# A causal mask by matmul, replaced by a copy, a selection in place and an exponential in place

### What is the reference?

```python
fg_mat = cs[:, :, None] - cs[:, None, :]
mask = jnp.tril(jnp.ones((Slen, Slen), dtype=bool))
log_fg_mat = jnp.where(mask, fg_mat, -jnp.inf)
log_D = log_fg_mat + ig[:, None, :]
max_log_D = jnp.max(log_D, axis=-1, keepdims=True)
D_mat = jnp.exp(log_D - max_log_D)
qk = jnp.einsum('hsd,htd->hst', qh, kh) / np.sqrt(DH)
C = qk * D_mat
normalizer = jnp.maximum(jnp.abs(C.sum(axis=-1, keepdims=True)), jnp.exp(-max_log_D))
h = jnp.einsum('hst,htd->hsd', C / (normalizer + EPS), vh)
...
x = x + (out @ Wo + bo)
h2 = _rmsnorm(x, gamma2)
gate = jax.nn.softmax(h2 @ Wg + bg, axis=-1)
combined = jnp.einsum('btd,edf,bte->btf', h2, We, gate)
return x + combined
```

### What was edited?

The mask's matmul, its mask tile and its identity are dropped. ScalarE copies the exponent from PSUM to `decay` (`arg_out`), GpSimd sets what the mask excludes to a large number in place with an affine selection (`sel`), and ScalarE takes the exponential in place (`exp`). The score products wait for the copy. The constants on GpSimd wait for the first normalized rows, the first loads of x go ahead of those of the context, half of a memset on VectorE becomes a piece of its own (`zero`), and the orders of all engines are new.

```diff
-PE_ORDER = [("X3", 4), ("oT", 3), ("X4", 4), ("past", 1), ("wo", 3), ("pv1", 1), ("X5", 4), ("X6", 4), ("X7", 4),
-            ("h2T", 3), ("sc_a", 2), ("sc_b", 2), ("gate", 3), ("arg0", 0), ("pt_a", 2), ("state", 0), ("lgT", 3),
-            ("qk0", 0), ("pt_b", 2), ("val_a", 2), ("val_b", 2), ("X0", 3), ("hT", 1), ("X1", 3), ("arg1", 0),
-            ("down", 1), ("q", 1), ("kv", 1), ("pv0", 0), ("X2", 3), ("qk1", 0)]
+PE_ORDER = [("qk0", 1), ("sc_a", 3), ("sc_b", 3), ("gate", 4), ("arg1", 1), ("pt_a", 3), ("state", 1), ("X0", 4),
+            ("pt_b", 3), ("val_a", 3), ("val_b", 3), ("lgT", 4), ("hT", 2), ("pv0", 1), ("qk1", 1), ("X1", 4),
+            ("down", 2), ("past", 1), ("q", 2), ("kv", 2), ("pv1", 1), ("X2", 4), ("X3", 4), ("oT", 3), ("wo", 3),
+            ("X4", 4), ("X5", 4), ("arg0", 0), ("X6", 4), ("X7", 4), ("h2T", 3)]
...
-ACT_ORDER = [("oT_hi", 3), ("past_out", 1), ("pv_out1", 1), ("h2", 3), ("h2_hi", 3), ("soft_a", 2), ("lg_t", 3),
-             ("exp0", 0), ("pt_hi_a", 2), ("soft_b", 2), ("pt_hi_b", 2), ("hT_hi", 1), ("lg_exp", 3), ("dt_hi", 1),
-             ("q_hi", 1), ("kv_hi", 1), ("exp1", 0), ("pv_out0", 0)]
+ACT_ORDER = [("h2_hi", 4), ("exp0", 1), ("soft_a", 3), ("pt_hi_a", 3), ("soft_b", 3), ("lg_t", 4), ("pt_hi_b", 3),
+             ("arg_out1", 1), ("hT_hi", 2), ("lg_exp", 4), ("pv_out0", 1), ("exp1", 1), ("dt_hi", 2), ("past_out", 1),
+             ("q_hi", 2), ("kv_hi", 2), ("pv_out1", 1), ("oT_hi", 3), ("arg_out0", 0), ("h2", 3)]
...
-POOL_ORDER = [("off", 1), ("rms", 3), ("rs_a", 1), ("keys", 0), ("en", 0), ("rs_b", 1), ("y", 1)]
+POOL_ORDER = [("en", 1), ("rs_a", 2), ("sel0", 1), ("keys", 1), ("rs_b", 2), ("sel1", 1), ("off", 1), ("y", 2),
+              ("rms", 3)]
...
-POOL_HEAD = [("start", 0), ("rstd", 0), ("rstd", 1), ("consts", 0), ("rstd", 2), ("row_a", 0), ("rstd", 3),
...
+POOL_HEAD = [("start", 0), ("rstd", 0), ("consts", 0), ("rstd", 1), ("rstd", 2), ("rstd", 3), ("row_a", 0), ("en", 0),
+             ("sel0", 0), ("keys", 0), ("sel1", 0), ("w_lo", 0), ("off", 0), ("en", 1), ("rs_a", 0), ("sel0", 1),
+             ("keys", 1), ("rs_b", 0), ("sel1", 1), ("row_a", 1), ("we_lo", 0), ("we_lo", 1)]
...
-SP_ORDER = [("qkv", 2), ("rows", 1), ("vals", 0), ("x", 0), ("out", 4), ("o", 2)]
-SP_HEAD = [("start", 0), ("gates", 0), ("weights", 0), ("rows0", 0), ("we", 0), ("vals", 0), ("bias", 0), ("x", 0),
-           ("rows", 0), ("vals", 1), ("gates", 1)]
+SP_ORDER = [("qkv", 2), ("vals", 1), ("rows", 0), ("out", 4), ("x", 0), ("o", 2)]
+SP_HEAD = [("start", 0), ("gates", 0), ("weights", 0), ("rows0", 0), ("we", 0), ("gates", 1), ("bias", 0)]
...
-LAST_LAG = 4
+LAST_LAG = 5
...
                 for b in range(2):
                     sp.dma_start(x_all[:, b], tok(x[b])).then_inc(xin[b], 16)
+                for b in range(2):
                     sp.dma_start(c_all[:, b], tok(ctx_in[b])).then_inc(cin[b], 16)
                 sp.wait_ge(consts, 1)
                 load_vals(0)
...
             def more_consts():
-                for buf, v in ((ident_bf, 0.0), (ones3, 1.0), (a_rows, 1.0)):
+                pool.wait_ge(p_xn, 1)
+                for buf, v in ((ones3, 1.0), (a_rows, 1.0)):
                     made(pool.memset(buf[:, :], v))
-                for buf, v in ((mask4, 0.0), (block_mask, 1.0)):
+                for buf, v in ((block_mask, 1.0),):
                     made(pool.memset(buf[:, :, :], v))
                 for k in range(3):
                     pool.wait_ge(const_chain, n)
                     made(pool.affine_select(out=m_rows[0:SLOPE, :, :], in_=m_rows[0:SLOPE, :, :],
                                             compare_op=ALU.not_equal, fill=-1.0, base=-k,
                                             pattern=[[-3, NH], [0, S]], channel_multiplier=1))
-                for m, fill in ((ident_bf, 1.0),):
-                    made(pool.affine_select(out=m[:, :], in_=m[:, :], compare_op=ALU.not_equal, fill=fill,
-                                            base=0, pattern=[[-1, P]], channel_multiplier=1))
-                made(pool.affine_select(out=mask4[:, :, :], in_=mask4[:, :, :], compare_op=ALU.is_ge, fill=MASK,
-                                        base=0, pattern=[[0, 2 * NC], [1, P]], channel_multiplier=-1))
                 made(pool.affine_select(out=block_mask[:, :, :], in_=block_mask[:, :, :], compare_op=ALU.is_ge,
                                         fill=0.0, base=0, pattern=[[-DH, HH], [0, VW]], channel_multiplier=1))
                 pool.wait_ge(const_chain, n)
...
                                        wg_b[:, 0, :].unsqueeze(2).to_broadcast([P, NH, DH]), ALU.mult)\
                         .then_inc(kw_ready, 1)
                     done(kw_ready, b + 1 if b < 2 else 0)
+                if piece in ("sel0", "sel1"):
+
+
+                    p = int(piece[-1])
+                    for i in range(2):
+                        pool.wait_ge(arg_copied, HH * b + 2 * p + i + 1)
+                        pool.affine_select(out=decay[:, i, :].rearrange("p (n s) -> p n s", s=P),
+                                           in_=decay[:, i, :].rearrange("p (n s) -> p n s", s=P),
+                                           compare_op=ALU.is_ge, fill=MASK, base=0, pattern=[[0, 2 * NC], [1, P]],
+                                           channel_multiplier=-1).then_inc(masked, 1)
+                    done(masked, HH * b + 2 * p + 2 if b < 2 else 0)
                 if piece == "off":
...
                     for j in range(NJ):
                         act.wait_ge(kv_done, NJ * b + j + 1)
                         act.activation(kv_part(j, 0), (w0, w1)[j][:, :], ACT.Copy).then_inc(kv_hi, 1)
-                if piece in ("exp0", "exp1"):
+                if piece in ("arg_out0", "arg_out1"):
                     p = int(piece[-1])
                     wait(act, c_ready, HH * b + 2 * p)
                     for i in range(2):
                         act.wait_ge(mb_ready, HH * b + 2 * p + i + 1)
-                        act.activation(decay[:, i, :], bank_pair[i][:, :], ACT.Exp, scale=-1.0).then_inc(d_ready, 1)
+                        act.activation(decay[:, i, :], bank_pair[i][:, :], ACT.Copy).then_inc(arg_copied, 1)
+                if piece in ("exp0", "exp1"):
+                    p = int(piece[-1])
+                    for i in range(2):
+                        act.wait_ge(masked, HH * b + 2 * p + i + 1)
+                        act.activation(decay[:, i, :], decay[:, i, :], ACT.Exp, scale=-1.0).then_inc(d_ready, 1)
                 if piece in ("pv_out0", "pv_out1"):
                     p = int(piece[-1])
                     act.wait_ge(pv_done, 2 * b + p + 1)
...
                     dve.wait_ge(gwload, 16 * 2)
                     dve.tensor_tensor(gw_kv[:, :], gw_raw[:, D:2 * D], gw_raw[:, 2 * D:3 * D], ALU.add)\
                        .then_inc(gw_sum, 1)
+                if piece == "zero":
                     half = NG * T8 * 4 * H // 2
                     dve.memset(kv_all[:, 0:half].bitcast(mybir.dt.uint32), 0).then_inc(grp_zeroed, 1)
                 if piece == "stat":
...
                         hh = 2 * p + i
                         fill(bank_pair[i], c_ready, HH * b + 2 * p + 2)
                         for j in range(NJ):
-                            pe.matmul(bank_pair[i][:, j * NC * P:(j + 1) * NC * P],
-                                      a_rows[:, j * P:(j + 1) * P],
-                                      m_rows_v[:, :, hh, j * P:(j + 1) * P], start=(j == 0), stop=False,
-                                      skip_group_check=True)
-                    for i in range(2):
-                        pe.matmul(bank_pair[i][:, :], ident_bf[:, :], mask4[:, :, :].rearrange("p k s -> p (k s)"),
-                                  start=False, stop=True, skip_group_check=True).then_inc(mb_ready, 1)
+                            ins = pe.matmul(bank_pair[i][:, j * NC * P:(j + 1) * NC * P],
+                                            a_rows[:, j * P:(j + 1) * P],
+                                            m_rows_v[:, :, hh, j * P:(j + 1) * P], start=(j == 0), stop=(j == NJ - 1),
+                                            skip_group_check=True)
+                        ins.then_inc(mb_ready, 1)
                 if piece in ("qk0", "qk1"):
                     p = int(piece[-1])
-                    pe.wait_ge(d_ready, HH * b + 2 * p + 2)
+                    pe.wait_ge(arg_copied, HH * b + 2 * p + 2)
                     for n in range(NC * NJ):
                         j, c = divmod(n, NC)
                         for i in range(2):
```

More of the change, by code:

```diff
@@ L18 @@
 CELL_EPS = 1e-6
-PE_ORDER = [("X3", 4), ("oT", 3), ("X4", 4), ("past", 1), ("wo", 3), ("pv1", 1), ("X5", 4), ("X6", 4), ("X7", 4),
-            ("h2T", 3), ("sc_a", 2), ("sc_b", 2), ("gate", 3), ("arg0", 0), ("pt_a", 2), ("state", 0), ("lgT", 3),
-            ("qk0", 0), ("pt_b", 2), ("val_a", 2), ("val_b", 2), ("X0", 3), ("hT", 1), ("X1", 3), ("arg1", 0),
```

(41 more changed lines are left out.)

### What did one profiled run look like?

The page is one execution under the profiler, slowest core; times in us unless marked ns, Lnnn a source line. Parts: engine busy times, 40 slices in busy tenths (PEclk is TensorE's granted clock), DMA queues, the critical chain, the costliest instruction groups (busy, mean ns, idle before and its releaser), DMA issues.

```text
span 398.2 us, 8522 instructions
## 1 busy us (share of the span) xinstructions
PE 318.1 (80%) x3230; PEld 259.3 (65%) x3244; DVE 279.7 (70%) x667; ACT 118.5 (30%) x254; POOL 124.0 (31%) x197
## 2 busy tenths in 40 slices
PE   0573896766874899889979998999899688795976
PEld 0442663655673688678858886887688566573764
DVE  6548626548545877897788879778977877574555
ACT  1165442742232341134132423322341223120110
POOL 4395714176904500450242036004501340100100
PEclk9995776858886999999999999999999989989889
DMA  4941831293259039625923493368149124903000
GB/s 127 288 133 25 241 57 37 79 81 57 26 141 77 29 52 138 54 59 127 82 57 48 124 74 81 29 143 46 54 73 130 14 40 123 77 30 54 0 28 26
DMA packets 138345, 31.43 MB, mean 79 GB/s; under 512 B 120497, under 2 KB 136113, under 8 KB 138305
## 3 DMA queue, kind: packets, MB, share of 16 engines
q1 hardware_dynamic: 137808, 30.76, 48.8%
q10 hardware_dynamic: 496, 0.13, 0.1%
HBM read 20.05 MB, written 10.49 MB: 77 GB/s over the span
## 4 chain that ended last, share of the span: by engine, by line
PE 51%; DVE 16%; ACT 9%; DMA 8%; POOL 6%; issue 5%; SPq 3%; another core or an unknown queue 1%; DVEq 0%; POOLq 0%; ACTq 0%
PE bank_o L1331 7%; PE w L1187 7%; PE bank_x L1168 5%; PE bank_x L1170 4%; PE bank_x L1169 4%; PE w L1176 4%; PE bank_m L1318 3%; PE w L1348 3%; PE w L1168 3%; DMA o_dram<-work 2%; PE w L1169 2%; PE w L1170 2%; DVE fbs L885 2%; DMA q_grp<-q_dram 2%; DMA x_all<-in_x 2%
## 5 line engine op out<-in xcount | busy, mean ns | idle before, releaser
L1148 DVE SCALAR_TENSOR_TENSOR work<-bank_x,gate,work 128x256 f32<-128x256 f32 x128 | 61.6, 481 | 18.1 <-PE bank_x L1170 14.7
L1168 PE MATMUL bank_x<-we_hi,h_hi 128*128 128x512 f32 x128 | 54.7, 428 | 3.1 <-DVE work L1148 3.1
L1170 PE MATMUL bank_x<-we_hi,h_lo 128*128 128x512 f32 x128 | 51.6, 403 | 0.0
L1169 PE MATMUL bank_x<-we_lo,h_hi 128*128 128x512 f32 x128 | 51.2, 400 | 0.0
L657 POOL TENSOR_TENSOR off<-off,wg_b 128x264 f32<-128x264 f32 x8 | 5.7, 708 | 124.8 <-ACT hm L831 124.8
L1331 PEld LDWEIGHTS bank_o<-vals,cell 128*128 128x128 f32 x256 | 33.2, 206 | 2.6 <-DVE cell L1059 0.9
L1331 PE MATMUL bank_o<-vals,cell 128*128 128x33 f32 x256 | 32.7, 285 | 1.3 <-DVE cell L1059 0.7
L1168 PEld LDWEIGHTS bank_x<-we_hi,h_hi 128*128 128x128 f32 x128 | 24.6, 193 | 12.2 <-DVE work L1148 5.1
L1187 PE MATMUL w<-kv_all,q_grp 128*32 128x128 f16 (+1 forms) x768 | 24.9, 295 | 7.6 <-DMA q_grp<-q_dram 5.5
L1170 PEld LDWEIGHTS bank_x<-we_hi,h_lo 128*128 128x128 f32 x128 | 24.5, 192 | 5.6
L1187 PEld LDWEIGHTS w<-kv_all,q_grp 128*32 128x32 f16 (+1 forms) x768 | 20.9, 112 | 10.9 <-DMA q_grp<-q_dram 6.1
(11 more groups left out here) (244 smaller groups left out, 779.9 us busy)
## 6 DMA issues: line engine op xcount, KB each, us to landing
kv_dram<-kv_nat SPq DMA_DIRECT2D x8, 512.0 KB, 3.7
kv_all<-kv_dram SPq DMA_DIRECT2D x64, 64.0 KB, 4.4
vals<-in_ctx SPq DMA_DIRECT2D x16, 128.0 KB, 3.8
we_raw<-in_L_ffn_We SPq DMA_DIRECT2D x2, 1024.0 KB, 7.8
work<-in_x SPq DMA_DIRECT2D x8, 256.0 KB, 2.8
q_dram<-q_nat SPq DMA_DIRECT2D x8, 256.0 KB, 3.2
q_grp<-q_dram SPq DMA_DIRECT2D x8, 256.0 KB, 6.3
o_dram<-work SPq DMA_DIRECT2D x32, 64.0 KB, 4.2
```

Source lines behind the costliest of these rows:

```text
L1148: dve.scalar_tensor_tensor(out=acc[:, j, :], in0=bank_x[k % 2][:, u * D:(u + 1) * D], scalar=gate[:, j, ex:ex + 1], in1=(base if ex == 0 e ...
L1168: pe.matmul(dst, a_hi, b_hi, start=start, stop=False, skip_group_check=True)
L1169: pe.matmul(dst, a_hi, b_lo, start=False, stop=False, skip_group_check=True)
L1170: return pe.matmul(dst, a_lo, b_hi, start=False, stop=stop, skip_group_check=True)
```

### What were the times without the change?

| | before |
|---|---|
| median of 3 runs | 399.65 us (399.49 to 402.41) |
| profiled execution | 400.13 us, span 398.2 us |
| granted TensorE clock, mean | 0.914 of full speed |
| TensorE busy (matmuls) | 318.1 us, 80% |
| VectorE busy | 279.7 us, 70% |
| GpSimd busy | 124.0 us, 31% |
| ScalarE busy | 118.5 us, 30% |
| chain of waits that ended last | TensorE 51%, VectorE 16%, ScalarE 9%, DMA 8%, GpSimd 6% |

### Faster or slower?

New time over old: 1.0256, so slower.

The changed kernel took 410.63 us (median of 4 runs, 408.94 to 411.15) beside 399.57 us: 1.0256 times the time before, 95% interval 1.0198 to 1.0314. It was forecast 1.3% faster and is 2.6% slower. Medians count every run; the ratios and their intervals leave out runs in a second, slower state of the chip, so a ratio need not be that of the two medians beside it. The profiled execution took 408.94 us with a span of 407.1 us, against 398.2 us before.

A forecast was written before the change was run, and what follows sets the result against it. The prediction took TensorE to bound the middle, and waits between engines to decide the first two batches. Its sum was 399.65 - 5.5 + 2 - 1.5, about 394.7 us; it predicted 394.5 us, range 386 to 402.

The forecast's parts named there:

- That TensorE's work bounds the middle: Middle, 225 to 270 us: TensorE binds; removing four mask products saves 0.9 us a batch, 5.5 us over six batches.
- That the added work lands on engines with room: ScalarE gets copies, 2.4 us a batch, and GpSimd four selections, about 2.6 us a batch; both have room.
- That the score products aren't released later and the order hides the longer path to VectorE: Score products wait only for the copy; product of scores and decay comes 0.64 + 0.59 us later, hidden in the middle.
- That the first two batches give back 2 us: First two batches, where waits between engines decide: four pairs with the longer path give back perhaps 2 us.
- That the orders gain 1.5 us through the earlier load of x: New orders: x no longer loads behind context, put at a gain of 1.5 us, though no row prices it.
- The way to no gain that was named, at 404 us: GpSimd's in-order queue delays products of scores and decay, and deeper lag stretches ramp and drain; ends near 404 us.

### Why was the prediction wrong?

The main cause of the slowdown: with the new orders of the engines' pieces the last batch takes 9.0 us longer from its first score product on VectorE to its output, 116.2 us against 107.2 us, and this way ends the kernel. Its scores came at the same time as before (288.4 and 288.5 us), its output 8.9 us later. Of the 9.0 us, 8.4 lie before the batch's q is sent to memory. The clock is not the reason: over this way TensorE was granted 0.97 of full speed in the mean, 0.94 before. In three kernels with the old round lists the way was 106.7 to 108.7 us, in five of the six with the new ones 116.1 to 117.9 us, with either mask and with three different heads of the lists. With the old mask put back into the new orders (and their loads and constants) the kernel took 406.33 us, 1.0154 times the time before. Which piece of the lists lengthens the way was not isolated.

The rest comes from GpSimd's selections: without them, in the new orders, the kernel took 1.0149 times the time before, with them 1.0256. The intervals of these two overlap a little (1.0070 to 1.0228, 1.0198 to 1.0314); the period of the middle (a round, from one batch to the next), 36.57 against 37.25 us at the same full clock, separates them.

The steps of the prediction, one by one:

- That TensorE's work bounds the middle, so that 0.9 us taken from a batch are won, 5.5 us in all. This step failed, and it carried the forecast. TensorE was busy 42.4 of 45 us, but the round is set by a loop over four engines that is on TensorE for 24.9 of its 37.07 us and on GpSimd, ScalarE and VectorE for most of the rest. Two of a batch's four mask products stood outside it, before a wait for ScalarE. With the mask's product taken out of the kernel before and nothing put in, that wait grew from 1.46 to 1.92 us, which is all that these two products took. The other two had made the loop 0.17 us longer. A round at full clock fell by 0.19 us, from 37.07 to 36.88 us; over the six batches that the forecast counted that is 1.1 us. The kernel's time was 1.0033 (0.9989 to 1.0078) times that of before, with rounds of 38.5 to 39.3 us where the granted clock was 0.91 to 0.96. The Trainium skill, page "Perfetto Trace Analysis", section "Identifying the Most-Contended Engine", says that TensorE's matmul busy share is no good measure of how near the engine is to its roofline. The trace agrees as far as it goes: at 94% busy, less work won next to nothing.
- That the added work lands on engines with room. The durations were right: the copy took 0.60 us (priced 0.59), a selection 0.69 us in the mean and 0.63 us in the median (priced 0.64). The step failed all the same, since room on GpSimd says nothing of whom its work disturbs. While selections ran, the last step of VectorE's x1 (x plus the normalized output of the cell), which reads two SBUF operands, took 1.57 us for its pair instead of 0.88 us, and it lies in the loop. The Trainium skill, page "SBUF — State Buffer", section "Who interferes with whom", says that a VectorE instruction with two SBUF inputs contends with a GpSimd instruction that reads SBUF, since the second input comes through a shared read interface. The trace agrees: 0.69 us more for the pair beside two selections, and 0.88 us again in the kernel without selections, whose round is 0.68 us shorter.
- That the score products aren't released later and the order hides the longer path to VectorE. In the middle this held, nearly: the second score step still waited 0.7 us a round for the exponential, with the selections and without. Copy and second pass cost nothing that shows (a round of 36.57 us with them and without selections, of 36.58 us with the old mask in the same orders).
- That the first two batches give back 2 us. Mis-sized: the first output went out 9.7 us late, 8.5 us of which the new orders do with the old mask.
- That the orders gain 1.5 us through the earlier load of x. The load came true: GpSimd's first step on the variances began at 7.85 us instead of 11.52 us, the first exponent left PSUM at 41.31 us instead of 44.20 us. But a memset of 3.47 us now stood ahead of the first score product on VectorE, which began at 47.67 us, after the 46.54 us of before. And where that product was brought forward to 42.47 us, by other heads of the lists and another order of SyncE's transfers, the kernel still took 1.0214 times the time before. The orders as a whole cost 1.54% where a gain was booked.
- The way to no gain that was named, at 404 us, held one thing that came true, a longer way through ramp and drain. Its other half, products of scores and decay held up by GpSimd's queue, is not what cost the middle: there the selections lengthened x1. Its price was 6.6 us short.

Would the old orders have saved the change? Not as tried: the new mask put into them took 411.67 us. There the first output was 5.0 us late, in part because a norm step of batch 0 stood behind selections of batch 1 in GpSimd's queue, and two rounds at a lower clock lost some 3 us more. A round at full clock took 37.01 us, as before the change. A better place for those pieces was not looked for.

### What carries over to other kernels?

An engine that is 94% busy in a stage may still only wait its turn in a loop: look at what ends its last idle microseconds and whether the work to be removed stands just before such a wait, and take the work out alone before paying for its replacement. Work moved to an engine with room has to be checked for what it shares with the critical engine, here VectorE's two-operand steps beside GpSimd's in-place pass. In a software pipeline read the round and the way of one batch apart: orders that shorten the round by 0.5 us and lengthen the way by 10 us lose with eight batches.

### What did the runs show of the hardware that was not expected?

VectorE and GpSimd delay each other. Beside two selections on GpSimd, VectorE's pair of 128x256 steps went from 0.88 to 1.57 us, that is by about the length of one selection, and a selection of 0.63 us took up to 0.83 us.

Less work for TensorE did not go with a higher clock. With the new mask in the old orders TensorE idled 37.01 - 33.92 = 3.1 us in a round at full granted clock (2.6 us before); the next round was granted 0.91 in the mean and took 38.58 us. Of it, the 6.8 us from 213.81 us on were granted 0.50, the lower of the clock's two levels (1.2 of 2.4 GHz). TensorE had just ended its longest wait of the round there, 1.9 us up to 212.67 us. This is the wait before which two mask products had stood. Between 150 and 300 us the kernel before had it four times, 1.46 to 1.48 us long, and its clock stayed at 1.00. The two kernels of the old orders without the product had it eight times, 1.8 to 1.9 us long, and at five of them the clock fell, at the latest 1.2 us after the wait. What made it fall was not tested.
